# Products two steps behind their scores, in one undivided block per step

## The chip, the cores and the metric

The kernel runs on one core of one Trainium2 chip. The metric is device time in microseconds (us), from one launch of the program; lower is better. Engines are named as the profile names them: PE is TensorE (PEld its weight loads), DVE is VectorE, ACT is ScalarE, POOL is GpSimd, SP is SyncE.

## What is computed

The input x has shape (4, 1024, 128): B = 4 batches of S = 1024 rows of D = 128. After a layer norm, two attention branches are added to x. Both have 16 heads of width 8; the second takes its projections from a mixture of experts. Cut to what matters:

```python
xn = _layernorm(x)
# branch 0: 16 query heads, 8 key/value heads repeated, and a compressive memory
scores = einsum('bsnd,btnd->bnst', q4, k4) * scale
a_dot = einsum('bnst,btnd->bsnd', softmax(scores), v4)
out0 = a_dot * (1 - w) + a_mem * w
# branch 1: projections are x @ Wm plus gated low-rank experts (2 of 8, chosen per batch)
q, k, v = _svd_moe(xn, ...q) * SCALE, _svd_moe(xn, ...k), _svd_moe(xn, ...v)
ctx = softmax(q @ k.T) @ v
out1 = _svd_moe(ctx, ...o)
return x + out0 + out1
```

Per batch and branch there are thus 16 heads of 1024 x 1024 scores, float32 in and out.

## The kernel before

Queries and keys are split into three bfloat16 parts each, stacked along the contraction, so that a product of bfloat16 rows gives scores of nearly float32 accuracy. The largest score of each query is found ahead, by a product of its own (the maxima) and a reduction, and is put into the query rows as two more contraction rows; the exponential then needs no bias per row.

Work is cut into groups of J = 4 heads (NG = 32 groups: 4 batches, 2 branches, 4 groups each), groups into two units of 512 queries (HQ), units into T = 8 steps of 128 keys. That makes 64 units and 512 steps (LAST); a batch is 16 units (RU) or 128 steps. In step s, counted by `u, kt = s // T, s % T`, the engines do this:

- TensorE: four scores (`scores(s, j)`, line 843, a 128x512 tile each, transposed: keys on partitions), for the maxima of a step 13 ahead (LEAD) two halves (`maxima(s, h)`, line 828, two matmuls each into a slot of two banks), and the products of the exponentials of the step before with the values (`pv`, line 863). The scores and maxima use one half of the array's rows per matmul, alternating; products use a quarter of its columns per head. A float32 matmul stands as two instructions in the profile.
- ScalarE: the exponential of each score (line 678), 128x512, out of PSUM into `p_exp`.
- VectorE: a reduction over 1024 keys for each half of the maxima (line 1134).

PSUM has eight banks. Banks 0 to 2 are a ring for scores (`score_ring`, `score_bank`): entry i takes bank i % 3, and `score_bank_free` (line 792) makes TensorE wait until entry i - 3 was taken by ScalarE. Banks 3 to 6 are two slots for maxima (`slot_ring`), freed by VectorE's reduction. Bank 7 gathers the products of a group over its 16 steps (`pv_bank`). The first product block of a group (`opens`) waits until ScalarE has copied the last group's products out (`evacuate`, line 646).

Other work is put into the steps by tables. `A_ROW` gives each unit of a batch a task of TensorE whose result ScalarE takes, through the ring of scores (turning x, projections of the next batch, turning the gathered heads); `act_step(u)` says in which step of the unit. `D_ROW` gives tasks whose result VectorE takes, through a slot, in step `K_DVE` = 2 (expert weights, memory, output). In step `K_HEADS` of every second unit the products of the finished group are turned (`turn_heads`, line 872). GpSimd splits queries and keys into their parts (`split`), SyncE loads them from DRAM. Each engine's instructions stand in the order of the code, and it waits on semaphores in that order. In a step, TensorE's order is written out by hand in the loop at lines 900 to 935: scores 0 and 1, first maxima, task, half the products (columns 0 to 255), scores 2 and 3, second maxima, the other half of the products.

Of the kernel before, what the change touches and what calls it, by code (L numbers as in the profile page):

```python
# [11 lines left out]
def attention_mix_kernel(nc, x, w_attn, w_main, u_t, v_er, s_er, b_qkv, b_o, g_w1, g_b1, g_w2, g_b2,  # L12
# [52 lines left out]
    with ctx:  # L65
# [44 lines left out]
        rest = sb("rest", [128, S])  # L110
        part_hi = sb("part_hi", [128, 4, S], BF16)
# [19 lines left out]
        p_exp = sb("p_exp", [128, 2, J, HQ])  # L131
# [5 lines left out]
        mixed = sb("mixed", [128, T, D])  # L137

# [108 lines left out]
        def has_pv(s):  # L247
            return 0 <= s - 1 < LAST
# [28 lines left out]
        for s in range(FIRST, LAST):  # L277
# [64 lines left out]
        def store_part(eng, k, b, c, done):  # L342
            part = (part_hi[:, k, :], part_mid[:, k % 2, :], part_lo[:, k % 2, :])[c]
# [90 lines left out]
        def _(pool):  # L434
# [28 lines left out]
            def split(k, b):  # L463
# [9 lines left out]
                pool.tensor_copy(part_hi[:, k, :], full[:, k, :]).then_inc(split_step, 1)  # L473
                pool.wait_ge(split_step, n + 1)
                pool.tensor_tensor(rest[:, :], full[:, k, :], part_hi[:, k, :], ALU.subtract)  # L475
                pool.tensor_tensor(part_mid[:, k % 2, :], full[:, k, :], part_hi[:, k, :],  # L476
# [64 lines left out]
            for s in range(LAST):  # L541
# [4 lines left out]
                if kt == 6 and turns_heads(u):  # L546
# [28 lines left out]
        def _(act):  # L575
# [96 lines left out]
            for s in range(LAST):  # L672
                u, kt = s // T, s % T
                for j in range(J):
                    if j == 0 and s >= 2:
                        act.wait_ge(pv_done, s - 1)
                    act.wait_ge(scores_ready, J * s + j + 1)
                    nc.scalar.activation(p_exp[:, s % 2, j, :], score_bank("score", J * s + j), ACT.Exp,  # L678
                                         scale=SCALE).then_inc(exp_done, 1)
                    if j == 1 and kt == 1 and u >= 2 and u % 2 == 0:  # L680
                        evacuate(u // 2 - 1)
                    if j == 1 and kt == K_HEADS and turns_heads(u):
                        take_heads(u // 2 - 1, score_bank("heads", u))
                    if j == 1 and kt == act_step(u) and placed(A_ROW, u):
# [21 lines left out]
        def _(pe):  # L706
# [140 lines left out]
            def pv(q, side):  # L847

# [372 lines left out]
```

## Time and profile before

| | us |
|---|---|
| median of 3 runs | 1343.28 (1342.83 to 1343.35) |
| profiled execution, its own time | 1343.88 |
| its span, first to last instruction | 1342.1 |
| PE busy | 1281.3 |
| DVE busy | 1243.2 |
| ACT busy | 1172.4 |
| POOL busy | 244.7 |

Busy times are unions of an engine's instructions; the ends of matmuls are modelled, so that a busy TensorE is not one at its peak. An instruction's length is longer than the distance between two starts where an engine lets one begin before the last has ended, as VectorE's reductions and ScalarE's exponentials do. The profile's timeline merges neighbours of one kind into one row with a count. In brackets stands the idle time of the engine before a row and what ended it.

### The profile page before, as it was taken

How to read it: one execution, taken by the hardware profiler on the slowest of the kernel's cores; microseconds unless marked ns; L12 is line 12 of the kernel's file. 1: busy time of each engine (PE TensorE's matmuls, PEld its weight loads, DVE VectorE, ACT ScalarE, POOL GpSimd, SP SyncE). 2: the span in 40 equal slices, each digit the busy share in tenths (PEclk: the TensorE clock that was granted, in tenths of full speed). 3: DMA queues.
4: the chain of work that ended last, by engine and by line, in shares of the span. 5: the costliest groups of instructions: out<-in, count | busy, mean ns of one | idle time of the engine just before them, and what ended most of it. 6: DMA issues, size and time to landing. Idle time of an engine off the chain costs nothing.

```text
span 1342.1 us, 31375 instructions
## 1 busy us (share of the span) xinstructions
PE 1281.3 (95%) x12608; PEld 379.4 (28%) x12608; DVE 1243.2 (93%) x1304; ACT 1172.4 (87%) x2223; POOL 244.7 (18%) x371
## 2 busy tenths in 40 slices
PE   2799999999999999999999999999999999999997
PEld 1222222332222322232222232233222232222223
DVE  6899999999999999999999999999999999999980
ACT  3179998989999899899999989898999989999996
POOL 4052004204301003301321100320430100000010
PEclk8599999999999999999999999999999999999999
DMA  6333223333223233223243222333322333222100
GB/s 174 67 84 80 45 53 68 79 61 77 71 52 62 55 63 71 74 53 61 63 86 61 63 56 50 67 81 61 76 71 53 62 56 61 62 61 63 28 4 17
DMA packets 70805, 85.57 MB, mean 64 GB/s; under 512 B 23844, under 2 KB 42148, under 8 KB 70660
## 3 DMA queue, kind: packets, MB, share of 16 engines
q1 hardware_dynamic: 64960, 69.38, 25.0%
q0 software_dynamic: 4016, 12.98, 3.3%
q8 instruction: 99, 1.62, 0.5%
q10 hardware_dynamic: 1684, 1.20, 0.3%
q14 instruction: 46, 0.38, 0.1%
HBM read 66.21 MB, written 14.68 MB: 60 GB/s over the span
## 4 chain that ended last, share of the span: by engine, by line
PE 79%; DVE 15%; issue 3%; DMA 1%; ACT 1%; POOL 1%; SPq 0%; POOLq 0%; ACTq 0%; DVEq 0%
PE psum L863 36%; PE psum L843 22%; PE psum L828 15%; DVE neg_max L1134 13%; PE psum L738 2%; PE psum L872 1%; PE psum L743 1%; PE psum L768 1%; DMA x_all<-in_x 1%; PE psum L788 1%; ACT p_exp L678 1%; DMA max_q<-q_parts 0%; PE psum L774 0%; DVE bn_st L948 0%; DVE ug L1074 0%
## 5 line engine op out<-in xcount | busy, mean ns | idle before, releaser
L1134 DVE TENSOR_REDUCE neg_max<-psum 128x1 f32<-128x1024 f32 x1024 | 1178.2, 1218 | 44.7 <-PE psum L828 40.5
L678 ACT ACTIVATE p_exp<-psum 128x512 f32<-128x512 f32 x2048 | 1097.6, 598 | 101.2 <-PE psum L843 56.4
L863 PE MATMUL psum<-p_exp,v_now 128*32 128x256 f32 (+1 forms) x7936 | 648.1, 398 | 5.8 <-issue 4.0
L828 PE MATMUL psum<-max_k,max_q 48*128 48x512 bf16 x2048 | 409.3, 384 | 25.9 <-DVE neg_max L1134 18.4
L843 PE MATMUL psum<-exp_q,exp_k 50*128 50x512 bf16 x2048 | 420.0, 387 | 3.2 <-ACT p_exp L678 2.8
L863 PEld LDWEIGHTS psum<-p_exp,v_now 128*32 128x32 f32 x7936 | 156.5, 108 | 389.8 <-ACT p_exp L678 337.0
L843 PEld LDWEIGHTS psum<-exp_q,exp_k 50*128 50x128 bf16 x2048 | 111.0, 92 | 438.3 <-ACT p_exp L678 369.8
L828 PEld LDWEIGHTS psum<-max_k,max_q 48*128 48x128 bf16 x2048 | 103.1, 94 | 62.2 <-DVE neg_max L1134 42.2
L521 POOL CAST max_rows<-neg_max 128x16 bf16<-128x16 f32 x64 | 12.7, 199 | 480.4 <-DVE neg_max L1134 480.4
L529 POOL TENSOR_TENSOR ctx_all<-heads_sb,sum_inv 128x128 f32<-128x128 f32 x64 | 25.6, 423 | 225.2 <-DVE sum_inv L1141 225.1
L461 POOL COPY v_now<-v_all 128x256 f32<-128x256 f32 x32 | 12.8, 400 | 273.4 <-PE psum L863 273.4
L1141 DVE RECIPROCAL sum_inv<-heads_sb 128x32 f32<-128x32 f32 x32 | 11.1, 346 | 29.3 <-ACT heads_sb L638 29.3
L475 POOL TENSOR_TENSOR rest<-full,part_hi 128x1024 f32<-128x1024 f32 x14 | 30.0, 2145 | 1.1
L479 POOL TENSOR_TENSOR part_lo<-rest,part_mid 128x1024 bf16<-128x1024 f32 x14 | 29.9, 2136 | 1.1
L476 POOL TENSOR_TENSOR part_mid<-full,part_hi 128x1024 bf16<-128x1024 f32 x14 | 29.9, 2133 | 0.0
L473 POOL CAST part_hi<-full 128x1024 bf16<-128x1024 f32 x14 | 14.5, 1038 | 66.6 <-ACT full L604 66.6
L872 PE MATMUL psum<-ident,pv_sb 128*128 128x128 f32 x128 | 21.0, 286 | 0.9 <-ACT pv_sb L646 0.9
L738 PE MATMUL psum<-xnt,w_now 128*128 128x512 f32 x32 | 20.4, 725 | 0.0
L646 ACT ACTIVATE pv_sb<-psum 128x512 f32<-128x512 f32 x32 | 19.3, 605 | 1.2 <-PE psum L863 1.2
L604 ACT ACTIVATE full<-psum,bias 128x512 f32<-128x512 f32 x16 | 11.1, 694 | 10.3 <-PE psum L738 9.5
L738 PE MATMUL psum<-xnt,w_a 128*128 128x512 f32 x32 | 19.2, 703 | 0.5 <-ACT xnt L593 0.5
L872 PEld LDWEIGHTS psum<-ident,pv_sb 128*128 128x128 f32 x128 | 13.4, 141 | 13.2 <-ACT p_exp L678 8.7
(102 smaller groups left out, 352.6 us busy)
## 6 DMA issues: line engine op xcount, KB each, us to landing
max_q<-q_parts SPq DMA_DIRECT2D x62, 192.0 KB
max_q<-q_parts SPq DMA_DIRECT2D x62, 128.0 KB
max_k<-k_parts SPq DMA_DIRECT2D x64, 96.0 KB
exp_q<-q_parts SPq DMA_DIRECT2D x64, 96.0 KB
exp_k<-k_parts SPq DMA_DIRECT2D x64, 96.0 KB
max_k<-k_parts SPq DMA_DIRECT2D x64, 64.0 KB
max_q<-q_parts SPq DMA_DIRECT2D x64, 64.0 KB
exp_q<-q_parts SPq DMA_DIRECT2D x64, 64.0 KB
```

Source lines behind the costliest of these rows:

```text
L475: pool.tensor_tensor(rest[:, :], full[:, k, :], part_hi[:, k, :], ALU.subtract)
L476: pool.tensor_tensor(part_mid[:, k % 2, :], full[:, k, :], part_hi[:, k, :], ALU.subtract).then_inc(split_step, 1)
L479: pool.tensor_tensor(part_lo[:, k % 2, :], rest[:, :], part_mid[:, k % 2, :], ALU.subtract).then_inc(split_step, 1)
L529: last = pool.tensor_tensor(ctx_all[:, (2 * group + h) % (2 * RU), :, :].rearrange("p t (j d) -> p t j d", j=J), heads_sb[:, :, :, h, 0:HD ...
L646: nc.scalar.activation(pv_sb[:, :], pv_bank, ACT.Identity).then_inc(pv_evac, 1)
L678: nc.scalar.activation(p_exp[:, s % 2, j, :], score_bank("score", J * s + j), ACT.Exp, scale=SCALE).then_inc(exp_done, 1)
L738: nc.tensor.matmul(dst, w, xnt[:, h * HQ:(h + 1) * HQ], start=True, stop=True).then_inc(to_act, 1)
L828: mm = nc.tensor.matmul(dst[:, c * HQ:(c + 1) * HQ], max_q[64 * c:64 * c + KR, mg % 2, 2 * p + h, q0:q0 + 128], max_k[64 * c:64 * c + KR, ...
L843: nc.tensor.matmul(score_bank("score", n), exp_k[at:at + KX, g % 2, p, kt * 128:(kt + 1) * 128], exp_q[at:at + KX, g % 2, p, half * HQ:(ha ...
L863: last = nc.tensor.matmul(pv_bank[32 * j:32 * j + 32, cols], v_rows, p_exp[:, q % 2, j, cols], start=opens, stop=(half == 1 and t == T - 1 ...
L872: last = nc.tensor.transpose(dst[:, t * 128:(t + 1) * 128], pv_sb[:, t * 128:(t + 1) * 128], ident[:, :])
L1134: nc.vector.tensor_reduce(neg_max[:, mu % 2, col:col + 1], max_slot("max", n), AX.X, ALU.max, negate=True).then_inc(ring_free, 1)
```

## The change

The order of TensorE in a step becomes: scores 0 and 1, all products of the step two before (`LAG` = 2) as four matmuls of 512 columns, score 2, first maxima, score 3, turning of heads or task, second maxima. The tasks of a unit move to its last two steps (step 7 in even units, 6 in odd ones), the turning of heads from step 3 to 4, with their places in the ring of scores behind score 3; VectorE's reciprocals and GpSimd's division follow by one step. ScalarE's copy of the finished products moves behind the third exponential of its step. `p_exp` gets a third buffer. To make room, `part_hi` gets two buffers instead of four and `rest` shares its memory with `mixed`; two waits guard that. There are as many scores, maxima and tasks as before, and 7936 product instructions become 4096.

```diff
-        rest = sb("rest", [128, S])
-        part_hi = sb("part_hi", [128, 4, S], BF16)
+        part_hi = sb("part_hi", [128, 2, S], BF16)
...
-        p_exp = sb("p_exp", [128, 2, J, HQ])
+        p_exp = sb("p_exp", [128, 3, J, HQ])
...
+        rest = mixed[:, :, :].rearrange("p t d -> p (t d)")
...
+        LAG = 2
         FIRST, LAST = -LEAD, NU * T
-        END = LAST + 1
+        END = LAST + LAG
         N_MAX = 2 * LAST
-        K_HEADS, K_DVE = 3, 2
+        K_HEADS, K_DVE = 4, 2
 
         def act_step(u):
 
-            return 1 if u % 2 == 0 and u % RU else T - 1
+            return T - 1 - u % 2
...
             for j in range(J if has_scores(s) else 0):
                 score_ring.append(("score", J * s + j))
-                if j == 1 and kt == K_HEADS and turns_heads(u):
+                if j == 3 and kt == K_HEADS and turns_heads(u):
                     score_ring.append(("heads", u))
-                if j == 1 and kt == act_step(u) and placed(A_ROW, u):
+                if j == 3 and kt == act_step(u) and placed(A_ROW, u):
                     score_ring.append(("task", u))
...
+                if b > 1:
+                    pool.wait_ge(out_stored, (b - 1) * 16)
...
-                    if j == 0 and s >= 2:
-                        act.wait_ge(pv_done, s - 1)
+                    if j == 0 and s >= 3:
+                        act.wait_ge(pv_done, s - 2)
...
-                    if j == 1 and kt == 1 and u >= 2 and u % 2 == 0:
+                    if j == 2 and kt == 1 and u >= 2 and u % 2 == 0:
                         evacuate(u // 2 - 1)
...
-            def pv(q, side):
-
+            def pv(q):
 
                 u, t = q // T, q % T
                 half = u % 2
                 opens = t == 0 and half == 0
-                if opens and side == 0:
-                    return
-                cols = slice(0, HQ) if opens else slice(side * (HQ // 2), (side + 1) * (HQ // 2))
                 pe.wait_ge(exp_done, J * (q + 1))
...
-                    last = nc.tensor.matmul(pv_bank[32 * j:32 * j + 32, cols], v_rows, p_exp[:, q % 2, j, cols],
-                                            start=opens, stop=(half == 1 and t == T - 1 and side == 1))
-                if side == 1:
-                    last.then_inc(pv_done, 1)
+                    last = nc.tensor.matmul(pv_bank[32 * j:32 * j + 32, :], v_rows, p_exp[:, q % 3, j, :],
+                                            start=opens, stop=(half == 1 and t == T - 1))
+                last.then_inc(pv_done, 1)
...
                 if has_scores(s):
                     scores(s, 0)
                     scores(s, 1)
+                if has_pv(s):
+                    pv(s - LAG)
+                if has_scores(s):
+                    scores(s, 2)
                 if has_max(s):
                     maxima(s, 0)
                 first_work(s, 0)
                 if has_scores(s):
+                    scores(s, 3)
                     if kt == K_HEADS and turns_heads(u):
                         score_bank_free("heads", u)
                         turn_heads(u // 2 - 1, score_bank("heads", u))
                     if kt == act_step(u) and placed(A_ROW, u):
                         score_bank_free("task", u)
                         prepare(*placed(A_ROW, u), score_bank("task", u))
-                if has_pv(s):
-                    pv(s - 1, 0)
-                if has_scores(s):
-                    scores(s, 2)
-                    scores(s, 3)
                 if has_max(s):
                     maxima(s, 1)
                 first_work(s, 1)
-                if has_pv(s):
-                    pv(s - 1, 1)
...
                     if part == 0:
                         dve.wait_ge(heads_taken, b * RG + HG)
+                        dve.wait_ge(split_step, 3 * (4 * min(b + 2, B) - 2))
...
-                if kt == 5 and turns_heads(u):
+                if kt == 6 and turns_heads(u):
                     invert_sums(u // 2 - 1)
```

In the built program, TensorE's instructions of one step before the change stand like this (line 843 scores, 828 maxima, 863 products; the semaphores on which an instruction waits in brackets):

```order
L843 MATMUL psum<-exp_q,exp_k 128x512 [waits exp_done] x2
L828 MATMUL psum<-max_k,max_q 128x512 [waits max_loaded_odd,ring_free]
L828 MATMUL psum<-max_k,max_q 128x512
L863 MATMUL psum<-p_exp,v_now 32x256 [waits exp_done]
L863 MATMUL psum<-p_exp,v_now 32x256 x3
```

That is half a step; the other half repeats it. After the change, a whole step of TensorE and the start of the next (846 scores, 831 maxima, 862 products):

```order
L846 MATMUL psum<-exp_q,exp_k 128x512 [waits exp_done] x2
L862 MATMUL psum<-p_exp,v_now 32x512 [waits exp_done]
L862 MATMUL psum<-p_exp,v_now 32x512 x3
L846 MATMUL psum<-exp_q,exp_k 128x512 [waits exp_done]
L831 MATMUL psum<-max_k,max_q 128x512 [waits max_loaded_odd,ring_free]
L831 MATMUL psum<-max_k,max_q 128x512
L846 MATMUL psum<-exp_q,exp_k 128x512 [waits exp_done]
L831 MATMUL psum<-max_k,max_q 128x512 [waits ring_free]
L831 MATMUL psum<-max_k,max_q 128x512
L846 MATMUL psum<-exp_q,exp_k 128x512 [waits exp_done] x2
L862 MATMUL psum<-p_exp,v_now 32x512 [waits exp_done]
```

The products moved from two places into one, behind the first pair of scores, which both wait for an exponential; the second pair of scores stands behind them, with the maxima in between. On ScalarE the turned heads stood between the second and the third exponential of a step before the change (678 exponentials, 638 the turned heads):

```order
L678 ACTIVATE p_exp<-psum 128x512 [waits scores_ready,pv_done]
L678 ACTIVATE p_exp<-psum 128x512 [waits scores_ready]
L638 ACTIVATE heads_sb<-psum 128x288 [waits heads_turned]
L678 ACTIVATE p_exp<-psum 128x512 [waits scores_ready] x2
L678 ACTIVATE p_exp<-psum 128x512 [waits scores_ready,pv_done]
```

After it (681 and 641) they stand behind the fourth:

```order
L681 ACTIVATE p_exp<-psum 128x512 [waits scores_ready,pv_done]
L681 ACTIVATE p_exp<-psum 128x512 [waits scores_ready] x3
L641 ACTIVATE heads_sb<-psum 128x288 [waits heads_turned]
L681 ACTIVATE p_exp<-psum 128x512 [waits scores_ready,pv_done]
```

The copy of ScalarE moved from the middle of a step to its end, as the entry in the ring of scores did; tasks that ScalarE takes moved likewise.

## Rows read from the trace of the kernel before

**Rows 1.** The page: span, engines' busy time, granted clock (tenths, 40 slices), chain by engine.

```profile
span 1342.1 us, 31375 instructions
...
PE 1281.3 (95%) x12608; PEld 379.4 (28%) x12608; DVE 1243.2 (93%) x1304; ACT 1172.4 (87%) x2223; POOL 244.7 (18%) x371
...
PEclk8599999999999999999999999999999999999999
...
PE 79%; DVE 15%; issue 3%; DMA 1%; ACT 1%; POOL 1%; SPq 0%; POOLq 0%; ACTq 0%; DVEq 0%
```

**Rows 2.** Windows, one batch: width, busy us and instructions by engine, clock, DMA.

```profile
454.60:773.50 318.90, 315.21 (x3154) 92.32 (x3152) 306.39 (x305) 291.60 (x554) 61.57 (x92) 1.00 0.30 64
```

**Rows 3.** Timeline, no task near: start us, length us, engine, line, operation, count.

```profile
699.20 8.01 DVE L1134 TENSOR_REDUCE neg_max<-psum 128x1 f32<-128x1024 f32 x7
...
700.94 0.64 PE L863 MATMUL psum<-p_exp,v_now 128*32 128x256 f32 x8
...
701.51 0.41 PE L843 MATMUL psum<-exp_q,exp_k 50*128 50x512 bf16 x2
...
701.74 0.41 PE L828 MATMUL psum<-max_k,max_q 48*128 48x512 bf16 x2
...
702.08 0.64 PE L863 MATMUL psum<-p_exp,v_now 128*32 128x256 f32 x8
...
703.18 0.64 PE L863 MATMUL psum<-p_exp,v_now 128*32 128x256 f32 x8
```

**Rows 4.** Timeline where a 512-wide product block stands undivided; idle time in brackets.

```profile
712.59 1.07 PE L863 MATMUL psum<-p_exp,v_now 128*32 128x512 f32 x8 [0.41 <-issue]
...
713.59 0.39 PE L843 MATMUL psum<-exp_q,exp_k 50*128 50x512 bf16 x2
...
714.07 1.09 ACT L678 ACTIVATE p_exp<-psum 128x512 f32<-128x512 f32 x2 [0.60 <-PE psum L843]
```

**Rows 5.** Exponentials by line: count, ns least/median/most, first and last start.

```profile
L678 ACT ACTIVATE p_exp<-psum x2048: 589/597/697, 73.0 to 1328.3; 128x512 f32<-128x512 f32 x187
```

**Rows 6.** Timeline after the last maxima: scores, products and exponentials alone.

```profile
1303.93 0.39 PE L843 MATMUL psum<-exp_q,exp_k 50*128 50x512 bf16 x2
...
1304.25 0.64 PE L863 MATMUL psum<-p_exp,v_now 128*32 128x256 f32 x8
...
1304.35 1.57 ACT L678 ACTIVATE p_exp<-psum 128x512 f32<-128x512 f32 x3
...
1304.82 0.57 PE L843 MATMUL psum<-exp_q,exp_k 50*128 50x512 bf16 x2
```

**Rows 7.** Timeline around a task of eight products (line 743).

```profile
588.04 1.16 PE L743 MATMUL psum<-w_a,xnt 128*128 128x128 f32 x8
...
589.13 0.64 PE L863 MATMUL psum<-p_exp,v_now 128*32 128x256 f32 x8
...
589.70 0.39 PE L843 MATMUL psum<-exp_q,exp_k 50*128 50x512 bf16 x2
...
590.12 2.25 ACT L678 ACTIVATE p_exp<-psum 128x512 f32<-128x512 f32 x4 [0.29 <-PE psum L843]
...
590.35 2.36 DVE L1134 TENSOR_REDUCE neg_max<-psum 128x1 f32<-128x1024 f32 x2 [0.52 <-PE psum L828]
```

**Rows 8.** The chain in order of time: a transposing task and the output task.

```profile
725.97 0.59 PE psum L731 x4
...
454.61 2.02 PE psum L788 x16
```

**Rows 9.** Timeline: the copy of the finished products, and the block behind it.

```profile
1296.26 0.60 ACT L646 ACTIVATE pv_sb<-psum 128x512 f32<-128x512 f32 x1
...
1296.97 1.06 PE L863 MATMUL psum<-p_exp,v_now 128*32 128x512 f32 x8 [0.42 <-issue]
```

**Rows 10.** Timeline where the maxima wait for the reductions.

```profile
541.05 2.35 DVE L1134 TENSOR_REDUCE neg_max<-psum 128x1 f32<-128x1024 f32 x2
...
542.33 0.39 PE L828 MATMUL psum<-max_k,max_q 48*128 48x512 bf16 x2 [0.55 <-DVE neg_max L1134]
```

More of the change, by code:

```diff
@@ L247, in has_pv @@
         def has_pv(s):
-            return 0 <= s - 1 < LAST
+            return 0 <= s - LAG < LAST
         def turns_heads(u):
@@ L342, in store_part @@
         def store_part(eng, k, b, c, done):
-            part = (part_hi[:, k, :], part_mid[:, k % 2, :], part_lo[:, k % 2, :])[c]
+            part = (part_hi[:, k % 2, :], part_mid[:, k % 2, :], part_lo[:, k % 2, :])[c]
             dst, at = ((q_parts, c), (k_parts, PARTS - 1 - c))[k % 2]
@@ L472, in split @@
                     pool.wait_ge(q_or_k, b * (2 * JOB) + (k // 2 - 1) * JOB)
-                pool.tensor_copy(part_hi[:, k, :], full[:, k, :]).then_inc(split_step, 1)
+                if b > 1:
+                    pool.wait_ge(out_stored, (b - 1) * 16)
+                pool.tensor_copy(part_hi[:, k % 2, :], full[:, k, :]).then_inc(split_step, 1)
                 pool.wait_ge(split_step, n + 1)
-                pool.tensor_tensor(rest[:, :], full[:, k, :], part_hi[:, k, :], ALU.subtract)
-                pool.tensor_tensor(part_mid[:, k % 2, :], full[:, k, :], part_hi[:, k, :],
+                pool.tensor_tensor(rest[:, :], full[:, k, :], part_hi[:, k % 2, :], ALU.subtract)
+                pool.tensor_tensor(part_mid[:, k % 2, :], full[:, k, :], part_hi[:, k % 2, :],
                                    ALU.subtract).then_inc(split_step, 1)
@@ L545, in _ @@
                     split_maxima(u + 1)
-                if kt == 6 and turns_heads(u):
+                if kt == 7 and turns_heads(u):
                     divide_heads(u // 2 - 1)
@@ L674, in _ @@
                 for j in range(J):
-                    if j == 0 and s >= 2:
-                        act.wait_ge(pv_done, s - 1)
+                    if j == 0 and s >= 3:
+                        act.wait_ge(pv_done, s - 2)
                     act.wait_ge(scores_ready, J * s + j + 1)
-                    nc.scalar.activation(p_exp[:, s % 2, j, :], score_bank("score", J * s + j), ACT.Exp,
+                    nc.scalar.activation(p_exp[:, s % 3, j, :], score_bank("score", J * s + j), ACT.Exp,
                                          scale=SCALE).then_inc(exp_done, 1)
-                    if j == 1 and kt == 1 and u >= 2 and u % 2 == 0:
+                    if j == 2 and kt == 1 and u >= 2 and u % 2 == 0:
                         evacuate(u // 2 - 1)
-                    if j == 1 and kt == K_HEADS and turns_heads(u):
+                    if j == 3 and kt == K_HEADS and turns_heads(u):
                         take_heads(u // 2 - 1, score_bank("heads", u))
-                    if j == 1 and kt == act_step(u) and placed(A_ROW, u):
+                    if j == 3 and kt == act_step(u) and placed(A_ROW, u):
                         name, part, r = placed(A_ROW, u)
@@ L995, in _ @@
                     dve.wait_ge(first_split, n - 1)
-                nc.vector.tensor_tensor(first_rest[:, half], full[:, k, half], part_hi[:, k, half],
+                nc.vector.tensor_tensor(rest[:, half], full[:, k, half], part_hi[:, k, half],
                                         ALU.subtract).then_inc(first_step, 1)
                 dve.wait_ge(first_step, 2 * n + 1)
-                nc.vector.tensor_copy(part_mid[:, k, half], first_rest[:, half]).then_inc(first_step, 1)
+                nc.vector.tensor_copy(part_mid[:, k, half], rest[:, half]).then_inc(first_step, 1)
                 dve.wait_ge(first_step, 2 * n + 2)
-                nc.vector.tensor_tensor(part_lo[:, k, half], first_rest[:, half], part_mid[:, k, half],
+                nc.vector.tensor_tensor(part_lo[:, k, half], rest[:, half], part_mid[:, k, half],
                                         ALU.subtract).then_inc(first_split, 1)
```

1 line of the change is left out of this document (removed).

## Prediction

> **What bounds the kernel now.** I read the page first. TensorE is busy 95% of the span, VectorE 93%, ScalarE 87%, the granted clock stands at 9 tenths or more from the third slice on, and TensorE makes up 79% of the chain that ended last [rows 1]. Three engines are nearly full at once, so I went on to the stretch of one batch, 318.9 us for 128 steps: VectorE works 306.4 us of it [rows 2]. A stretch without tasks in the timeline shows why [rows 3]. Seven reductions take 8.01 us from the first start to the last end; each lasts 1.22, so they start every (8.01 - 1.22) / 6 = 1.13 us, and a step of two takes 2.26 us. TensorE's half step, from one half block of products to the next, is 702.08 - 700.94 = 1.14 us. Both engines go at the same pace, and neither waits long for the other. What a reader should see in those rows is the evenness: the two pairs of maxima are 1.1 us apart, the two half blocks too, and ScalarE gets two scores every 1.1 us. A task of 1.09 us on TensorE (588.04 to 589.13) then costs VectorE only 0.52 us of idle time [rows 7], because a filled slot stands ready. So a step costs 2.26 us without tasks and 2.49 us with all extra work (318.9 / 128).
>
> **What the change does to TensorE's own work.** The half blocks take 701.51 - 700.94 = 0.57 us each [rows 3]; an undivided block of 512 columns takes 713.59 - 712.59 = 1.00 us [rows 4]. That gives back 0.14 us a step. Scores to products takes 0.32 us (1303.93 to 1304.25) [rows 6], scores to maxima 0.23 us (701.51 to 701.74) and maxima to products 0.34 us (701.74 to 702.08) [rows 3]. The new step is then 0.32 (scores 0 and 1) + 1.00 + three pairs of 0.23 = 2.01 us against 2.25 to 2.28 before. Were TensorE all that counts, the change would gain.
>
> **The wait that the change makes.** The scores have three banks in a ring. Score 1 of a step takes the bank of score 2 of the step before, so it waits until that score's exponential has ended. That was so before, but there score 2 went out in the middle of a step, half a step ahead. Now score 2 stands behind the whole block of products, and the block stands behind score 1. The products themselves, two steps behind, have nothing to wait for; they are queued behind a score that does. This closes a ring once a step, and each of its parts has a row:
>
> From the start of a score that follows a 512-wide block to the start of its exponential: 714.07 - 713.59 = 0.48 us; ScalarE was idle before it [rows 4]. The exponential: 0.60 us [rows 5]. From its end to the start of the score on its bank: the exponential of 1304.35 ends at 1304.95, and the second score of the pair at 1304.82, which together last 0.57 us and alone 0.39, starts at 1305.00: 0.05 us [rows 6]. From that second score to the first product: 0.32 less the 0.02 by which the second of a pair follows the first, 0.30 us [rows 6]. The block: 1.00 us [rows 4]. The sum is 0.48 + 0.60 + 0.05 + 0.30 + 1.00 = **2.43 us a step**, 0.17 more than the 2.26 of now. Nothing can hide it: while the block runs, ScalarE has three scores at most, which it takes one every (1.57 - 0.60) / 2 = 0.49 us [rows 6], and then runs dry.
>
> The bounds of this sum: after a half block the same start of an exponential took 590.12 - 589.70 = 0.42 us [rows 7], which gives 2.37. At the other end, ScalarE's copy ends at 1296.86 and the products waiting for it start at 1296.97, 0.11 us instead of 0.05 [rows 9], and a block behind maxima starts after 0.34 instead of 0.30 [rows 3]; that gives 2.53. I take 2.43, as the 0.48 was read behind just such a block.
>
> **What the tasks cost on top.** Count from the start of score 2. The score 1 that closes the ring can go at 0.48 + 0.60 + 0.05 = 1.13. Until then TensorE has scores 2 and 3 with the first maxima (two pairs, 0.46), the second maxima (0.23) and score 0, some 0.7 in all, so 0.4 us are spare. The second maxima also need a slot: a reduction started at 541.05 and let the maxima behind it go at 542.33, 1.28 later [rows 10]; from a score behind its block to the next reduction are 590.35 - 589.70 = 0.65 us [rows 7], so the step's second reduction starts at 0.65 + 1.13 = 1.78, the one a step earlier at -0.65, and the slot is free at 0.63. That too lies inside 1.13.
>
> Long tasks for ScalarE (12 a batch for three batches, 36): 0.46 + 0.10 for the change of tile shape (0.34 - 0.23) + 1.09 + 0.23 + 0.02 = 1.90, which is 0.77 late: 27.7 us. Short ones, of 0.59 us [rows 8] (turning x and the gathered heads, 12; turning the products, 31): TensorE is through at 1.40, but with a task in the ring score 1 takes the bank of score 3, whose exponential begins 0.49 later: 1.62, so 0.49 late: 43 x 0.49 = 21.1 us. Output tasks of 2.02 us [rows 8], behind the second maxima: 0.63 + 0.34 + 2.02 + 0.02 = 3.01, 1.88 late: 3 x 1.88 = 5.6 us. Weights and memory, nine of 1.09: 0.95 late each, 8.6 us. ScalarE's copy of the products, 31 times: it starts at 0.97, ends at 1.57 and lets the block go 0.11 later at 1.68 instead of 1.43: 7.8 us. ScalarE's copies of task results cost nothing where it runs dry anyway. VectorE's other work is 306.4 - 256 x 1.13 = 17 us a batch; 0.17 us a step is spare for it, so what comes in lumps alone counts: my estimate is a quarter, 4 us a batch, 12 us (bounds none and 17 a batch). Together 82.8 us.
>
> Moved at no cost: SyncE's and GpSimd's order is the same but for later steps, the two added waits (on an output that was stored, and on the split of a batch) are for things finished some units earlier, and a third buffer of exponentials only loosens a wait. The shared buffer for the remainder is idle when a split uses it. If one of these covers were gone, it would be a few us a batch at unit starts.
>
> **The sum.** Scores run from 73.0 to 1328.3 + 0.6 = 1328.9, 1255.9 us [rows 5]. The new stretch: 510 steps x 2.43 + two steps without products x 2.26 + 82.8 = 1326.6 us, 70.7 more. What lies before and behind stays. The profiled execution took 1343.88 us, 0.6 above the median of 1343.28, so 1414.6 becomes **1414 us**, 5% slower.
>
> **Rivals.** Faster, the opposite side: the ring isn't the bound, because a score's exponential follows sooner than the rows say. It decides where the ring takes under 2.26 us. Then VectorE's idle time of 318.9 - 306.4 = 12.5 us a batch [rows 2] is what there is to win, 3.85 batches long, 48 us; half to three quarters of it gives 1307 to 1319, say 1310. For it speaks TensorE's 79% of the chain; against it, that the ring would have to be 0.11 under its lower bound. Chance 4%. The Trainium skill (TensorEngine Tiling (Array Packing), Key Properties) states that changing the tiling mode drains TensorE; by that rule alone two of a step's four changes go and the time falls as in this rival, and the 0.57 against half of 1.00 agrees with it.
>
> VectorE's slots bind instead: the two pairs of maxima now stand close together, with the block between one step's second and the next step's first. From one second reduction: 1.28 + 0.23 + 0.32 + 1.00 + 0.65 = 3.48 to the next but one first reduction, plus 1.13, so 4.61 for two steps, 2.31 a step. If the bank ring is under that, every task falls through nearly whole, some 110 us: 510 x 2.31 + 110 = 1288, or 32 more: 1376. Chance 7%.
>
> Much slower: TensorE now waits 0.4 us a step, and if the granted clock fell to the lower level of 1.2 GHz in a tenth of the steps, the block and the pairs there take about 1.2 us more a step: 51 x 1.2 = 61, 1475. Against it, the clock's tenths stay at 9 in the last slices, where TensorE waits for ScalarE [rows 1]. Chance 4%. No change: the ring comes out near 2.28 with the tasks hidden: 2%.
>
> **How the numbers follow.** The forecast has 83%. At 2.37 a step the steps give 31 us back and each of some 110 late events takes 0.06 more: 1390, and without VectorE's lumps and the tile changes 1373. At 2.53 it is 51 more less 9 from the events, 1456, and with more of VectorE's work some 1463. This range also holds the slot rival and leaves out the other two. A difference of 0.2% is about what a measurement of this kernel can tell from none: faster 4%, within it 2%, slower 94%.
>
> **What would show it.** In the changed profile: steps without tasks 2.4 us long; ScalarE idle 0.3 to 0.5 us once a step before score 2's exponential, released by the score; TensorE's score 1 released by an exponential; blocks of 1.00 us; every engine less full, VectorE near 88%; ScalarE and the products' wait a large part of the chain. Wrong it would be if VectorE's reductions still started every 1.13 us without gaps, or if score 1 found its bank free.

## The result, and the profile after

The changed kernel takes 1428.64 us (median of 4 runs, 1427.73 to 1429.92) where the kernel before takes 1343.32 on the same chip: 6.3% longer, ratio 1.0634 (95% interval 1.0621 to 1.0648). The prediction was 1414, range 1373 to 1463.

The page of the changed kernel, the lines that answer to [rows 1], and VectorE's and ScalarE's largest groups (count, busy us, mean ns, idle us before them and its releaser):

```profile
span 1428.1 us, 23695 instructions
...
PE 1308.7 (92%) x8768; PEld 325.8 (23%) x8768; DVE 1281.3 (90%) x1304; ACT 1151.8 (81%) x2223; POOL 244.6 (17%) x371
...
PEclk8599999999999999999999999999999999999999
...
PE 52%; DVE 40%; issue 4%; ACT 2%; DMA 1%; POOL 1%; SPq 0%; DVEq 0%; POOLq 0%
...
L1130 DVE TENSOR_REDUCE neg_max<-psum 128x1 f32<-128x1024 f32 x1024 | 1203.3, 1216 | 91.2 <-PE psum L831 79.9
L681 ACT ACTIVATE p_exp<-psum 128x512 f32<-128x512 f32 x2048 | 1077.4, 602 | 202.0 <-PE psum L846 198.7
```

All engines are less full, ScalarE most: 81% instead of 87. The granted clock stands where it stood in every tenth of the page, so the loss is waiting and, but for some 3 us (see the last experiment), not a slower TensorE. ScalarE's exponentials wait 198.7 us for scores. The exponentials' line gives the stretch, as [rows 5] did before:

```profile
L681 ACT ACTIVATE p_exp<-psum x2048: 588/597/684, 73.2 to 1413.5; 128x512 f32<-128x512 f32 x187
```

From 73.2 to 1414.1 it is 1340.9 us, 85.0 more than the 1255.9 of before; what lies ahead and behind is 1 us longer (1428.1 - 1340.9 = 87.2 against 86.2). The timeline in the window of [rows 3], one step without a task (846 scores, 862 products, 681 exponentials, 1130 reductions):

```profile
697.18 9.59 DVE L1130 TENSOR_REDUCE neg_max<-psum 128x1 f32<-128x1024 f32 x8 [0.52 <-PE psum L831]
...
700.32 1.06 PE L862 MATMUL psum<-p_exp,v_now 128*32 128x512 f32 x8
...
701.32 0.39 PE L846 MATMUL psum<-exp_q,exp_k 50*128 50x512 bf16 x1
...
701.74 2.06 ACT L681 ACTIVATE p_exp<-psum 128x512 f32<-128x512 f32 x4 [0.33 <-PE psum L846]
...
702.21 0.57 PE L846 MATMUL psum<-exp_q,exp_k 50*128 50x512 bf16 x2
702.39 0.09 PEld L846 LDWEIGHTS psum<-exp_q,exp_k 50*128 50x128 bf16 x1 [0.30 <-ACT p_exp L681]
...
702.71 1.06 PE L862 MATMUL psum<-p_exp,v_now 128*32 128x512 f32 x8
```

The block returns after 702.71 - 700.32 = 2.39 us, and 339 of the 510 steps have this length. Its parts can be read off. Score 2 starts at 701.32 behind the block, its exponential at 701.74 (0.42). ScalarE had been idle for 0.33 and now takes four in a row without a gap. That exponential ends 0.60 later at 702.34; score 1's weights load at 702.39, released by an exponential (0.05); the block follows at 702.71 (0.32) and lasts to the next score 2 (1.00). The sum is 0.42 + 0.60 + 0.05 + 0.32 + 1.00 = 2.39.

Two lines in this profile mislead. VectorE's eight reductions stand in one row without a gap. But they start every (9.59 - 1.22) / 7 = 1.196 us instead of every 1.13, and as each lasts 1.22, they still touch. And the chain of waits gives VectorE 40% and ScalarE 2%, since the second maxima's slot comes free only just before they start, and the chain follows that link. Whether VectorE sets the pace is seen where it has nothing left to do, in the tail behind the last maxima:

```profile
1391.05 0.60 PE L846 MATMUL psum<-exp_q,exp_k 50*128 50x512 bf16 x3
1391.48 2.06 ACT L681 ACTIVATE p_exp<-psum 128x512 f32<-128x512 f32 x4 [0.33 <-PE psum L846]
...
1392.13 0.39 PE L846 MATMUL psum<-exp_q,exp_k 50*128 50x512 bf16 x1 [0.47 <-ACT p_exp L681]
1392.45 1.06 PE L862 MATMUL psum<-p_exp,v_now 128*32 128x512 f32 x8
...
1393.44 0.60 PE L846 MATMUL psum<-exp_q,exp_k 50*128 50x512 bf16 x3
```

No maxima and no reductions are left, and the step is still 1393.44 - 1391.05 = 2.39 us, with TensorE itself idle for 0.47 before score 1. The ring of three score banks alone gives the whole length.

### The profile page after: what moved, and what is told of

It is laid out like the page before. It is cut to its first block, busy times and chain, and to the rows that moved or that the text cites. A ratio compares the mean times of both kernels' runs of the same rounds, so it can differ in the third digit from the quotient of the medians.

```text
span 1428.1 us, 23695 instructions
## 1 busy us (share of the span) xinstructions
PE 1308.7 (92%) x8768; PEld 325.8 (23%) x8768; DVE 1281.3 (90%) x1304; ACT 1151.8 (81%) x2223; POOL 244.6 (17%) x371
## 3 DMA queue, kind: packets, MB, share of 16 engines
q8 instruction: 69, 1.13, 0.3%
## 4 chain that ended last, share of the span: by engine, by line
PE 52%; DVE 40%; issue 4%; ACT 2%; DMA 1%; POOL 1%; SPq 0%; DVEq 0%; POOLq 0%
DVE neg_max L1130 36%; PE psum L862 20%; PE psum L846 14%; PE psum L831 11%; PE psum L741 2%; ACT p_exp L681 1%; PE psum L870 1%; PE psum L746 1%; PE psum L771 1%; DMA x_all<-in_x 1%; PE psum L791 1%; DVE ug L1069 1%; DVE xn L970 0%; DMA max_q<-q_parts 0%; PE psum L783 0%
## 5 line engine op out<-in xcount | busy, mean ns | idle before, releaser
L1130 DVE TENSOR_REDUCE neg_max<-psum 128x1 f32<-128x1024 f32 x1024 | 1203.3, 1216 | 91.2 <-PE psum L831 79.9
L681 ACT ACTIVATE p_exp<-psum 128x512 f32<-128x512 f32 x2048 | 1077.4, 602 | 202.0 <-PE psum L846 198.7
L846 PE MATMUL psum<-exp_q,exp_k 50*128 50x512 bf16 x2048 | 608.3, 384 | 10.2 <-ACT p_exp L681 5.2
L862 PE MATMUL psum<-p_exp,v_now 128*32 128x512 f32 x4096 | 549.3, 608 | 3.7 <-ACT p_exp L681 0.2
L831 PE MATMUL psum<-max_k,max_q 48*128 48x512 bf16 x2048 | 488.1, 390 | 59.5 <-DVE neg_max L1130 35.8
L846 PEld LDWEIGHTS psum<-exp_q,exp_k 50*128 50x128 bf16 x2048 | 148.5, 94 | 606.8 <-ACT p_exp L681 524.9
L862 PEld LDWEIGHTS psum<-p_exp,v_now 128*32 128x32 f32 x4096 | 81.6, 108 | 134.7 <-issue 126.9
L478 POOL TENSOR_TENSOR mixed<-full,part_hi 128x1024 f32<-128x1024 f32 x14 | 30.2, 2156 | 1.1
L482 POOL TENSOR_TENSOR part_lo<-mixed,part_mid 128x1024 bf16<-128x1024 f32 x14 | 29.8, 2127 | 1.1
```

Of the source, the lines that this page charges most:

```text
L478: pool.tensor_tensor(rest[:, :], full[:, k, :], part_hi[:, k % 2, :], ALU.subtract)
L482: pool.tensor_tensor(part_lo[:, k % 2, :], rest[:, :], part_mid[:, k % 2, :], ALU.subtract).then_inc(split_step, 1)
L681: nc.scalar.activation(p_exp[:, s % 3, j, :], score_bank("score", J * s + j), ACT.Exp, scale=SCALE).then_inc(exp_done, 1)
L831: mm = nc.tensor.matmul(dst[:, c * HQ:(c + 1) * HQ], max_q[64 * c:64 * c + KR, mg % 2, 2 * p + h, q0:q0 + 128], max_k[64 * c:64 * c + KR, ...
L846: nc.tensor.matmul(score_bank("score", n), exp_k[at:at + KX, g % 2, p, kt * 128:(kt + 1) * 128], exp_q[at:at + KX, g % 2, p, half * HQ:(ha ...
L862: last = nc.tensor.matmul(pv_bank[32 * j:32 * j + 32, :], v_rows, p_exp[:, q % 3, j, :], start=opens, stop=(half == 1 and t == T - 1))
```

## The experiments

The theory is that bank ring: score 1 waits for the exponential of the score 2 before it, the undivided block is queued behind score 1, and the next score 2 behind the block. The rivals are the ring of VectorE's two slots, ScalarE's total work, the longer lag, and the new places of the tasks. All kernels are compared with the kernel before on the same chip (1342.5 to 1342.9).

**The exponential in the ring, longer.** One exponential of each step is cut into four of 128 columns: score 2's, which the ring runs through, or score 0's, which it doesn't.

```diff
-                    nc.scalar.activation(p_exp[:, s % 3, j, :], score_bank("score", J * s + j), ACT.Exp,
-                                         scale=SCALE).then_inc(exp_done, 1)
+                    pieces = 4 if j == 2 else 1
+                    for c in range(pieces):
+                        cols = slice(c * HQ // pieces, (c + 1) * HQ // pieces)
+                        last = nc.scalar.activation(p_exp[:, s % 3, j, cols], score_bank("score", J * s + j)[:, cols],
+                                                    ACT.Exp, scale=SCALE)
+                    last.then_inc(exp_done, 1)
```

Score 2:

> The changed kernel, but the exponential of score 2 alone is made in four pieces of 128 columns, the signal after the last. The same work, but it ends later by x; from ScalarE's rows (512 columns 0.60 us, 288 columns 0.43, 8 columns 0.28) I estimate x at 0.3 us (0.1 to 0.6). ScalarE has 0.33 us idle in each step. My theory: score 2's exponential stands in the ring, so every step grows by the whole x, 2.39 to about 2.7, and the time to some 1580 (1480 to 1740). If ScalarE's total work were the bound instead, this run and the next would grow alike.

Score 0 (`j == 0` in the first line):

> As the one before, but score 0's exponential is made in four pieces. The same added work on ScalarE, at a place that is not in the ring: it goes into the time in which ScalarE would run dry. My theory: steps without tasks stay at 2.39 us, and the time at 1425 to 1440 as long as x is under 0.33. If ScalarE's work or its count of instructions were the bound, the time would be that of the run before.

Score 2 in pieces takes 1505.61 us (ratio 1.1212, 1.1189 to 1.1234), 77 more than the changed kernel; score 0 in pieces 1430.99 (1.0656, 1.0635 to 1.0678), 2 more. Both give ScalarE the same extra work. The timeline with score 2 in pieces (850 scores, 866 products):

```profile
704.02 1.06 PE L866 MATMUL psum<-p_exp,v_now 128*32 128x512 f32 x8
...
705.02 0.39 PE L850 MATMUL psum<-exp_q,exp_k 50*128 50x512 bf16 x1
...
705.44 2.25 ACT L684 ACTIVATE p_exp<-psum 128x128 f32<-128x128 f32 x7 [0.32 <-PE psum L850]
...
706.28 0.39 PE L850 MATMUL psum<-exp_q,exp_k 50*128 50x512 bf16 x1 [0.18 <-ACT p_exp L684]
706.60 1.07 PE L866 MATMUL psum<-p_exp,v_now 128*32 128x512 f32 x8
```

From the exponential's start to score 1 are 0.84 us, where they were 0.65: the pieces add 0.19, and the step grows from 2.39 to 2.58, by all of it. The 0.42 ahead of it and the 0.32 behind stand unchanged. The size of the pieces' cost was overestimated (0.19, not 0.3), which is why the time lies low in what was expected. With score 0 in pieces the step stays at 2.39. So the time is set by that one exponential's place and not by ScalarE's work.

**The exponential in the ring, shorter.** Score 2's exponential covers 256 of 512 columns; the other half of its columns holds ones, so a part of the softmax is left out.

```diff
+            pool.memset(p_exp[:, :, 2, HQ // 2:HQ], 1.0)
...
-                    nc.scalar.activation(p_exp[:, s % 3, j, :], score_bank("score", J * s + j), ACT.Exp,
-                                         scale=SCALE).then_inc(exp_done, 1)
+                    cols = slice(0, HQ // 2 if j == 2 else HQ)
+                    nc.scalar.activation(p_exp[:, s % 3, j, cols], score_bank("score", J * s + j)[:, cols],
+                                         ACT.Exp, scale=SCALE).then_inc(exp_done, 1)
```

> The changed kernel, but the exponential of score 2 is made over 256 of its 512 columns; the other half of that buffer holds ones from the start, so a part of the softmax is left out. The exponential gets shorter by about 0.21 us, and the ring with it: 2.39 to 2.18. Then the slots of the maxima bind: 1.28 + 0.23 + 0.32 + 0.99 + 0.65 + 1.13 = 4.60 for two steps, 2.30 a step. I expect steps of 2.30 on average, and 1375 to 1400 in all. If the slots don't bind, 2.26 by the reductions alone and some 1365; if the bank ring isn't the bound, 1428 as before.

It takes 1384.44 us (1.031, 1.0289 to 1.033), 44 less than the changed kernel. Its timeline (833 maxima, 864 products):

```profile
701.37 1.07 PE L864 MATMUL psum<-p_exp,v_now 128*32 128x512 f32 x8
...
702.79 0.87 ACT L683 ACTIVATE p_exp<-psum 128x256 f32<-128x256 f32 x2 [0.17 <-PE psum L848]
...
703.23 0.39 PE L833 MATMUL psum<-max_k,max_q 48*128 48x512 bf16 x2 [0.25 <-DVE neg_max L1132]
...
703.76 1.06 PE L864 MATMUL psum<-p_exp,v_now 128*32 128x512 f32 x8
```

The bank ring is loosened by 0.2 us, and TensorE now waits for VectorE instead: the second maxima wait 0.25 for their slot. Here the step is 2.39, its neighbour is 2.20 (699.17 to 701.37), on average 2.30. That is the slot rival of the prediction (2.31): it stood 0.09 us under the bank ring, as the next limit.

**The block divided, in the new order.** The products go out in two halves, one where the block stands, one behind the second maxima; ScalarE's copy moves to step 2 of its unit.

```diff
                 if has_pv(s):
-                    pv(s - LAG)
+                    pv(s - LAG, 0)
...
                     maxima(s, 1)
                 first_work(s, 1)
+                if has_pv(s):
+                    pv(s - LAG, 1)
```

> The changed kernel, but the products go in two halves: one where the block stands, one behind the second maxima; the copy of the products moves behind the second exponential of the step after. The bank ring then holds half a block: 0.42 + 0.60 + 0.05 + 0.32 + 0.57 = 1.96 us. If the ring with the undivided block were the only loss, steps without tasks would fall from 2.39 to the reductions' 2.26 and the time to some 1345 to 1365. I expect that the slots of the maxima bind instead, as the two pairs still stand close together with both halves between one step's second and the next step's first: 1.28 + 0.32 + 0.57 + 0.32 + 0.57 + 0.65 + 1.13 = 4.84 for two steps, 2.42 a step, and 1430 to 1455.

1457.7 us (1.0854, 1.0838 to 1.087). Products in the timeline, with the second maxima of one step (865 products, 831 maxima):

```profile
713.25 0.64 PE L865 MATMUL psum<-p_exp,v_now 128*32 128x256 f32 x8
...
715.52 0.39 PE L831 MATMUL psum<-max_k,max_q 48*128 48x512 bf16 x2 [0.18 <-DVE neg_max L1136]
715.84 0.64 PE L865 MATMUL psum<-p_exp,v_now 128*32 128x256 f32 x8
...
718.11 0.64 PE L865 MATMUL psum<-p_exp,v_now 128*32 128x256 f32 x8
```

Steps of 2.59 and 2.27 alternate, 2.43 on average, and the maxima wait for VectorE: dividing the block alone puts the slot ring in the bank ring's place. So undividing it was no loss as such; in this order it saves 1457.7 - 1428.6 = 29 us.

**The block divided, in the order of before.** As the last one, but scores, maxima and halves in the order of before. What is left of the change is the lag and the places of tasks and heads.

```diff
                     scores(s, 1)
-                if has_pv(s):
-                    pv(s - LAG, 0)
-                if has_scores(s):
-                    scores(s, 2)
                 if has_max(s):
                     maxima(s, 0)
                 first_work(s, 0)
+                if has_pv(s):
+                    pv(s - LAG, 0)
                 if has_scores(s):
+                    scores(s, 2)
                     scores(s, 3)
```

> As the one before, but the first maxima stand between the first pair of scores and the first half, and the second pair of scores stands together, as before the change; the lag of two steps, the third buffer and the places of tasks are those of the change. Neither ring binds: bank ring 1.96, maxima half a step apart. Steps without tasks 2.26, time 1335 to 1365. If the lag, the buffers or the places of the tasks were the loss, it stays above 1400.

1396.76 us (1.0405, 1.0388 to 1.0423). The free steps came out as expected, 2.24 us each. The total didn't: from the first exponential to the last the profiled execution takes 1308.0 us, against 1255.9 in the kernel before, and with free steps of the same length these 52 us are in the late ones. In this order TensorE has no spare time between two halves, so a long task behind score 3 costs 1.33 us, the heads 0.86. In the changed kernel the same long tasks cost 0.74 to 0.78 and the heads 0.49, because TensorE waits there anyway.

**The lag alone.** The kernel before, with products two steps behind, three buffers of exponentials, and the copy and the heads one step later; all else, tasks too, as before.

```diff
-            return 0 <= s - 1 < LAST
+            return 0 <= s - LAG < LAST
...
-                    if j == 1 and kt == 1 and u >= 2 and u % 2 == 0:
+                    if j == 1 and kt == 2 and u >= 2 and u % 2 == 0:
                         evacuate(u // 2 - 1)
...
-                    pv(s - 1, 0)
+                    pv(s - LAG, 0)
```

> The kernel before with the lag of two steps, the third buffer and the shared memory alone: order of scores, maxima and halves and the places of tasks as before, only what follows the finished products (copy, heads, reciprocals) one step later. By my theory the lag costs nothing: steps 2.26, time 1330 to 1348, and a few us are won where the copy no longer holds up the block. If the lag itself were the loss, above 1400.

1363.28 us (1.0153, 1.0138 to 1.0168), some 15 over the upper end of what was expected. The free steps are 2.24, as long as before, so the lag is not at fault in them. What is late is step 1 of the even units, where their tasks stand, by 1.03 us each, 18 times. Products of such a step, first in the kernel before, then here:

```profile
633.08 0.64 PE L863 MATMUL psum<-p_exp,v_now 128*32 128x256 f32 x8
...
635.81 1.06 PE L863 MATMUL psum<-p_exp,v_now 128*32 128x512 f32 x8
```

```profile
643.68 0.64 PE L865 MATMUL psum<-p_exp,v_now 128*32 128x256 f32 x8
...
644.79 1.13 PE L741 MATMUL psum<-xnt,w_now 128*128 128x512 f32 x2
...
646.95 0.64 PE L865 MATMUL psum<-p_exp,v_now 128*32 128x256 f32 x8
...
649.68 1.07 PE L865 MATMUL psum<-p_exp,v_now 128*32 128x512 f32 x8 [0.42 <-issue]
```

Before, the step with the task and with the opening block, which waits for ScalarE's copy, takes 635.81 - 633.08 = 2.73 us; the last batch, which has no such tasks, shows the same length there. The task was free, since it ran where TensorE would have waited for the copy. With the lag the copy is a step later: the task's step takes 3.27 (646.95 - 643.68), and the next one, waiting for the copy again, 2.73.

**The lag, with its cover back.** If that is so, the even units' tasks have to move to step 2 as well.

```diff
         def act_step(u):
 
-            return 1 if u % 2 == 0 and u % RU else T - 1
+            return 2 if u % 2 == 0 and u % RU else T - 1
```

> This is the kernel of lag_alone (kernel before with products two steps behind, copy and heads one step later) with the even units' tasks moved from step 1 to step 2, ahead of the block that waits for the copy. Theory (in the kernel before the even units' tasks cost nothing because they stood where TensorE waits for the copy; moving the copy to step 2 took that cover away, and lag_alone paid 1.02 us for each of 18 tasks): the cover is back, 1363.3 less up to 18 x 1.02 = 18.4, so 1343 to 1349, and the steps with these tasks late by no more than those of units without one. Rival (the lateness in step 1 comes from the slot that the task takes of the maxima's ring, wherever it stands): 1358 to 1366.

1343.64 us (1.0009, 1.0000 to 1.0019). The same place:

```profile
634.95 0.64 PE L865 MATMUL psum<-p_exp,v_now 128*32 128x256 f32 x8
...
636.06 1.12 PE L741 MATMUL psum<-xnt,w_now 128*128 128x512 f32 x2
...
637.68 1.06 PE L865 MATMUL psum<-p_exp,v_now 128*32 128x512 f32 x8
```

The step with task and copy takes 637.68 - 634.95 = 2.73 again, and the kernel is as fast as the one before. The lag, the third buffer and the shared memory cost nothing that can be measured. From here the change can be counted up, one edit on top of the other: the new places of tasks and heads add 1396.8 - 1343.6 = 53 us, the new order of scores, maxima and halves 61 (to 1457.7), and the undivided block takes 29 back (to 1428.6). In another order of edits the shares could be others.

**The block at the step's end.** Undivided, but behind both pairs of scores and both maxima; ScalarE's copy moves behind the fourth exponential.

```diff
                     scores(s, 1)
-                if has_pv(s):
-                    pv(s - LAG)
-                if has_scores(s):
-                    scores(s, 2)
                 if has_max(s):
                     maxima(s, 0)
                 first_work(s, 0)
                 if has_scores(s):
+                    scores(s, 2)
+                if has_max(s):
+                    maxima(s, 1)
+                first_work(s, 1)
+                if has_scores(s):
                     scores(s, 3)
...
-                if has_max(s):
-                    maxima(s, 1)
-                first_work(s, 1)
+                if has_pv(s):
+                    pv(s - LAG)
```

> The changed kernel, but the undivided block goes last in the step: scores 0 and 1, first maxima, score 2, second maxima, score 3, task, block. With four scores a step and three banks, some score always waits for the exponential of the score that stands right behind the block, wherever the block is put: here score 3 for score 0. My theory expects the same 2.39 us in steps without tasks, and in all 1430 to 1465, as a task now stands whole in the ring. If the place between the pairs of scores mattered, the steps would change by 0.1 us or more.

1469.27 us in a single run. One step:

```profile
704.01 1.06 PE L862 MATMUL psum<-p_exp,v_now 128*32 128x512 f32 x8
...
705.01 0.39 PE L846 MATMUL psum<-exp_q,exp_k 50*128 50x512 bf16 x2
...
705.49 2.06 ACT L681 ACTIVATE p_exp<-psum 128x512 f32<-128x512 f32 x4 [0.39 <-PE psum L846]
...
706.14 0.39 PE L846 MATMUL psum<-exp_q,exp_k 50*128 50x512 bf16 x1
706.46 1.06 PE L862 MATMUL psum<-p_exp,v_now 128*32 128x512 f32 x8
```

The ring closes here too, through scores 0 and 3, with the same parts: 1.00, 0.48, 0.60 + 0.05, 0.32, in all 2.45 us. The first part after the block is the 0.48 of [rows 4], not the 0.42 of the changed kernel, which was not expected; the next section says why. The ring therefore doesn't depend on the place that the change chose.

**Tasks of odd units back in step 7.**

```diff
         def act_step(u):
 
-            return T - 1 - u % 2
+            return T - 1
```

> The changed kernel, but the tasks of odd units stay in step 7, as they were before the change, instead of step 6. In the changed kernel the pair of VectorE's scalings of the expert weights at the end of unit 7 took 2.98 us instead of 0.95 while GpSimd split the keys, which it starts as soon as the task of unit 7 was taken; three steps behind it are 2.7 to 3.1 us late. One step later GpSimd's split follows VectorE's scalings instead of meeting them. I expect the scalings back at about 1 us and 5 to 9 us off the time: 1419 to 1424. If the two don't disturb each other, 1428.

1416.25 us (1.0543, 1.0526 to 1.0561), 12 less than the changed kernel, more than expected. It undoes a collision between VectorE and GpSimd. Scalings of the experts' weights on VectorE (line 1069, before 1074), by count and ns least/median/most, in the kernel before, in the changed one, and in this one:

```profile
L1074 DVE TENSOR_SCALAR ug<-u_sb,gs x12: 274/285/755, 230.0 to 870.1; 128x128 f32<-128x128 f32 x12
```

```profile
L1069 DVE TENSOR_SCALAR ug<-u_sb,gs x12: 273/583/2162, 240.5 to 928.1; 128x128 f32<-128x128 f32 x12
```

```profile
L1069 DVE TENSOR_SCALAR ug<-u_sb,gs x12: 277/280/284, 240.1 to 919.2; 128x128 f32<-128x128 f32 x12
```

The timeline of the changed kernel at one of these places:

```profile
583.01 2.25 POOL L478 TENSOR_TENSOR mixed<-full,part_hi 128x1024 f32<-128x1024 f32 x1
...
584.45 2.98 DVE L1069 TENSOR_SCALAR ug<-u_sb,gs 128x128 f32<-128x128 f32 x2
...
585.22 2.12 POOL L479 TENSOR_TENSOR part_mid<-full,part_hi 128x1024 bf16<-128x1024 f32 x1
...
588.62 0.61 PE L831 MATMUL psum<-max_k,max_q 48*128 48x512 bf16 x2 [2.95 <-DVE neg_max L1130]
```

Two scalings that take 0.28 each in the last kernel take 2.98 together. They end at 587.43, GpSimd's second subtraction at 587.34. The reductions are queued behind them, and TensorE waits 2.95 us for a slot.

The wait has a second cost. After it the granted clock falls from 2.4 to 1.2 GHz for 3.4 us (the last numbers of the first line are the clock's share, the DMA's, and GB/s):

```profile
588.40:591.80 3.40, 3.19 (x14) 0.47 (x16) 2.42 (x3) 1.08 (x2) 2.93 (x5) 0.50 0.65 167
...
589.58 1.93 PE L862 MATMUL psum<-p_exp,v_now 128*32 128x512 f32 x8
...
591.44 0.55 PE L846 MATMUL psum<-exp_q,exp_k 50*128 50x512 bf16 x1
```

The block takes 591.44 - 589.58 = 1.86 us instead of 1.00. The same happens at the two other places, at 247.1 and 933.2 us, each after a wait of 2.94 or 2.95 us; at each the steps are 0.9 to 1.0 us longer for it, some 3 us of the 12. With the odd units' tasks in step 7 neither the collisions nor these falls of the clock are there: it stands at 1.00 from 83 to 1407 us, as in the kernel before from 80 to 1335. The kernel of the divided block in the order of before has the collisions too (a scaling of up to 2.16 us); about 13 of the 53 us for the places of tasks and heads lie in these steps.

## Why the prediction was right, and where it was off

**The bound and the mechanism** were right. The ring through score 1, the block and score 2 sets the step, and the two pieces runs, the short exponential and the tail show it. The block is 1.00 us as read in [rows 4], ScalarE is idle for more than 0.15 us before 462 of the 512 exponentials of score 2 (before 48 others in all), and score 1 is released by an exponential.

**Sizes**, in the stretch of the scores:

| term | predicted us | changed kernel us |
|---|---|---|
| 510 steps | 510 x 2.43 = 1239.3 | 510 x 2.39 = 1218.9 |
| two steps without products | 4.5 | 4.5 |
| 36 long tasks | 27.7 | 29.6 |
| 43 short tasks and heads | 21.1 | 21.2 |
| ScalarE's copy | 7.8 | 6.7 |
| tasks that VectorE takes | 5.6 + 8.6 = 14.2 | 36.7 |
| VectorE's lumps (the rest) | 12.0 | 23.3 |
| together | 1326.6 | 1340.9 |

The lateness of each event is read from the distances between blocks, less 2.39; the last row but one is what remains. That the time came within 15 us is partly luck: 20 us too many in the steps stand against 34 too few in VectorE's tasks and lumps.

**The step** was 0.04 too long, 20 us in all. The start of the exponential behind a block was taken as 0.48 from [rows 4]; it is 0.42, the other bound, as in [rows 7]. The last score to the block is 0.32, not 0.30, as score 1 starts alone. The prediction chose 0.48 as it "was read behind just such a block", but the block does not decide it. The score does: in [rows 4] it is score 0, in [rows 7] and in the changed kernel's ring score 2. Where ScalarE had been idle, score 0's exponential follows its score after 0.48 us in 47 of 50 cases of the kernel before, score 2's after 0.42 in 64 of 65; in the changed kernel it is 0.47 or 0.48 in 36 of 41 and 0.42 in 458 of 462, and with the block at the step's end, where score 0 closes the ring, 0.48 in 460 of 470. What differs is that score 0's exponential waits for two semaphores (scores_ready, pv_done) and score 2's for one. In the first two steps of the changed kernel, where the wait for pv_done is left out, score 0's starts after 0.41 too. So the second wait goes with the 0.06 us; no run takes it out of the other steps.

**Long and short tasks and the copy** came out within 2 us each, nearly all 0.74 to 0.78, 0.48 to 0.49 and 0.21 to 0.22 us late an event where 0.77, 0.49 and 0.25 were predicted.

**Tasks that VectorE takes** are the step that failed most, by 22.5 us. The prediction let the task start 0.63 + 0.34 = 0.97 after score 2, when the second maxima had their slot, and did not ask for the task's own. A memory task shows it:

```profile
636.65 0.39 PE L846 MATMUL psum<-exp_q,exp_k 50*128 50x512 bf16 x1
...
637.29 2.35 DVE L1130 TENSOR_REDUCE neg_max<-psum 128x1 f32<-128x1024 f32 x2 [0.25 <-PE psum L831]
...
638.58 1.16 PE L771 MATMUL psum<-mem_sb,elu_a 128*128 128x130 f32 x8 [1.09 <-DVE neg_max L1130]
```

The task takes the slot of the step's first maxima, which now stand shortly ahead of it in the same half of the step, and waits until that reduction has ended: 638.58 - 636.65 = 1.93 after score 2. Both pieces were in the prediction's own rows, 0.65 [rows 7] and 1.28 [rows 10], together 1.93. The miss is 0.96 a task: output 2.83 late instead of 1.88, memory 1.94 instead of 0.95, and the tasks for hidden, logits and gates, which were not counted at all, 1.06 to 1.16.

**"Moved at no cost"**, said of GpSimd's order, was wrong. The odd units' tasks end a step earlier, GpSimd's split of the next batch starts earlier with them, and meets VectorE's scalings. That is 12 us by the run with these tasks in step 7, the fall of the clock included, and about the difference in the lumps (23.3 against 12.0). Smaller late steps in units 6 and 7, 0.9 and 1.2 us each, were not traced to a cause.

**What would show it**: VectorE is 90% busy and not near 88%. Of its 38 us more, 25 are the reductions' (1203.3 against 1178.2 on the page before): they start less often, overlap less, and so cover more time; the scalings that grew add 6. And the chain names VectorE, where ScalarE and the products' wait were expected. The chain showed the limit next in line, 0.09 us under the one that binds.

**The rivals.** Faster did not come: TensorE's own work did shrink, 1.00 us for a block instead of two of 0.57, but in no run with an undivided block was it the bound. The slot rival was sized right and binds as soon as the bank ring is shortened or the block divided. The clock fell, but not in a tenth of the steps: three times for 3.4 us, which cost some 3 us and not 61. The Trainium skill (Perfetto Trace Analysis, Matmuls) advises to rotate groups through different PSUM banks, so that emptying one overlaps the next group's matmuls, and prefers larger matmuls. Three banks do rotate here; the trace shows that with a 1.00 us block queued between two scores the overlap ends 0.33 us a step too early for ScalarE.

No version that was run is faster than the kernel before; the lag with its tasks in step 2 equals it.

## What to carry to other kernels

Before making a block on an in-order engine larger or moving it, follow each ring of buffers through it once round (producer, consumer's start, consumer, release, whatever is queued between the release and the next producer) and compare the sum with the present step; splitting the block may only hand the bound to the next ring, so work out all of them. For each moved task ask two questions: which wait it was hidden behind at its old place, and whose buffer it takes at the new one. And follow what its result sets off on engines that seem idle. Read each part of a ring from the instruction that will stand in it, with its own waits: here a row of a neighbour with one semaphore more was 0.06 us a step off, 31 us in all.

## What the runs showed of the hardware that was not expected

While GpSimd subtracts 128x1024 tiles in SBUF (2.12 to 2.25 us each), a 128x128 scaling on VectorE that takes 0.28 us alone takes up to 2.16; of the two at 584.45 the first alone lasts 0.89 and ends at 585.34, GpSimd's first subtraction at 585.26, and the second ends 0.09 after GpSimd's next. The Trainium skill (SBUF — State Buffer, SBUF: two separate sides) states that the two engines share a pair of ports under an exclusive lock, which VectorE's instructions need in a two-port mode or with two inputs in SBUF, that whichever engine starts first holds it for the whole instruction, and that the other is blocked fully. The ends agree: each scaling finishes 0.08 to 0.09 us after a GpSimd instruction does, not at a fraction of its own speed. In which mode the scaling ran, no view here shows.

Four exponentials of 128 columns take 0.19 us more than one of 512 (0.84 against 0.65 from the start to the release of the next score).
